# A fused attention and feed-forward kernel on one core: reordered layer head and foot in six local-attention layers, and one rounding moved from VectorE to ScalarE

## The diff under test

Ternary feed-forward: `round_h` on DVE keeps the search for the largest value and the step size; the rounding of the 128x1024 tile itself is now an ACT activation (scale, bias) instead of a DVE tensor_scalar.

```diff
             def round_h(item):                       # DVE
                 dve.wait_ge(h_ready[item.seq], item.this)
                 largest(1, item, h[item.seq][:])
-                round_row(1, item, h[item.seq][:])
+            def round_h(item):                       # ACT
+                seq = item.seq
+                act.wait_ge(steps_made[1][seq], item.this)
+                act.activation(h[seq][:], h[seq][:], ACT.Identity, scale=steps[1][seq][:], bias=plus_round[:])\
+                    .then_inc(rounded[1][seq], 1)
-            pipeline(act, (1, silu_of_gate), (2, copy_xqT), (0, copy_hqT))
+            pipeline(act, (1, silu_of_gate), (2, copy_xqT), (0, round_h), (0, copy_hqT))
```

```diff
 def start(first, second):                            # PE
                     pe.wait_ge(xT_split[first.seq], first.this)
-                    pe.wait_ge(w_lo_done, layer_tiles + 1)
+                    turn_x(second, loads)
+                    pe.wait_ge(w_lo_done, weights)
                     query_or_key(0, first)
                     query_or_key(1, first, pairs[1])
...
                     value_half(0, first)
-                    pe.wait_ge(v_copied[first.seq], first.before * 2 + 1)
+                    pe.wait_ge(xT_split[second.seq], second.this)
+                    pe.wait_ge(cos_done[0][first.seq], first.this)
+                    query_or_key(0, second)
+                    pe.wait_ge(v_copied[first.seq], v_half)
                     value_half(1, first)
-                    turn_x(second, loads)
-                    turn_q(first)
+                    pe.wait_ge(cos_done[1][first.seq], first.this)
+                    turn_q(first, 1)
+                    pe.wait_ge(v_copied[first.seq], v_whole)
+                    value_half(0, second)
 def start(first, second):                            # DVE
+                    split_xT(second)
                     dve.wait_ge(tables_scaled, all_scaled)
-                    for i in range(2):
-                        times_sin(i, first, None, pairs[i])
-                        times_cos(i, first, None, pairs[i])
-                        sum_squares(i, first)
-                    split_xT(second)
+                    times_sin(0, first, None)
+                    times_cos(0, first, None)
+                    sum_squares(0, first)
+                    times_sin(1, first, None, pairs[1])
+                    sum_squares(1, first, first_key_sq)
+                    times_cos(1, first, None, pairs[1])
+                    add_first_keys(first)
 def start(first, second):                            # ACT
-                    for i in range(2):
-                        square(i, first, None, pairs[i])
-                        seed_norms(i, first)
+                    copy_xT(second)
+                    square(0, first, None)
+                    square_first_keys(first)
                     copy_values(0, first)
+                    seed_norms(0, first)
+                    seed_norms(1, first)
+                    square(0, second, first)
                     copy_values(1, first)
-                    copy_xT(second)
                     act.wait_ge(wo_lo_done, layer + 1)
-                    copy_qT(first, None)
+                    copy_qT(first, None, pairs[1])
                     mix_values(first)
+                    copy_values(0, second)
```

```diff
 def step(previous, item, following, second):         # DVE, attention
                     lower_scores(item, 1, last)
+                    if not following:
+                        second_tile = dve.snap(layer_tiles + 1)
+                        statistics(second_tile, dve.snap(layer_tiles + 2))
+                        normalise(second_tile, dve.snap(layer_tiles + 2))
                     values_out(item, last)
...
                 def start(before, this):             # DVE, feed-forward
-                    add_output(last_item)
+                    pass
...
-                    if following is not None:
+                    first, last = isinstance(t, int) and t == 0, following is None
+                    if not (first or last):
                         statistics(this, following)
...
+                            if f == FORDER[3] and first:
+                                add_output(last_item)
-                            dve.tensor_tensor(hidden_lo[0:FS, f - 1:f + 1, :], hidden[0:FS, f - 1:f + 1, :],
+                            dve.tensor_tensor(hidden_lo[g][0:FS], hidden[0:FS, f - 1:f + 1, :],
```

More of the change, by code:

```diff
@@ L606, in bit_feed_forward @@
         half_power = sb("half_power", [P, 1])
-        minus_round = sb("minus_round", [P, 1])
+        plus_round, minus_round = [sb(f"{sign}_round", [P, 1]) for sign in ("plus", "minus")]
         epsilon = sb("epsilon", [P, 1])
@@ L651, in _ @@
             pool.memset(ones[:], 1.0).then_inc(consts_made, 1)
+            pool.memset(plus_round[:], ROUND).then_inc(consts_made, 1)
             pool.memset(minus_round[:], -ROUND).then_inc(consts_made, 1)
-            pool.wait_ge(consts_made, 4)
+            pool.wait_ge(consts_made, 5)
             start_counts(pool, factored)
@@ L673, in _ @@
             start_counts(dve, moments_ready, xn_ready, peaked, unit_made, steps_made, h_ready, added)
-            start_counts(dve, rounded)
+            start_counts(dve, rounded[0])
             start_counts(dve, added)
@@ L752, in _ @@
             start_counts(act, xqT_copied, silu_done, hqT_copied)
+            start_counts(act, rounded[1])
             def silu_of_gate(item):
@@ L774, in copy_hqT @@
                                ACT.Identity, bias=minus_round[:]).then_inc(hqT_copied[seq], 1)
-            act.wait_ge(consts_made, 4)
-            pipeline(act, (1, silu_of_gate), (2, copy_xqT), (0, copy_hqT))
+            act.wait_ge(consts_made, 5)
+            pipeline(act, (1, silu_of_gate), (2, copy_xqT), (0, round_h), (0, copy_hqT))
         @block.tensor
@@ L782, in _ @@
             start_counts(pe, xT_ready, gate_ready, up_ready, hT_ready, down_ready)
-            pe.wait_ge(consts_made, 4)
+            pe.wait_ge(consts_made, 5)
             pe.wait_ge(setup, 1)
@@ L889, in local_layers @@
         rden = sb("rden", [P, HEADS])
+        probs_at = nc.sbuf_base
         probs = sb("probs", [P, 2, HALF, P])
@@ L897, in local_layers @@
         stage = probs[:, 0].rearrange("p i n -> p (i n)")[:, 0:SPLIT]
+        first_key_sq = probs[:, 1].rearrange("p i n -> p (i n)").rearrange("p (h d) -> p h d", d=HD)
         stats = [sb(f"stats{s}", [P, 6]) for s in range(SEQS)]
@@ L909, in local_layers @@
         hidden = gate
-        hidden_hi, hidden_lo = [nc.alloc_sbuf_tensor_at(f"hidden_{part}", [P, FCH, SEQS * P], F32R, offset=at)
-                                for part, at in (("hi", probsT_at), ("lo", oT_at))]
+        hidden_hi = nc.alloc_sbuf_tensor_at("hidden_hi", [P, FCH, SEQS * P], F32R, offset=probsT_at)
+        pair_bytes = 2 * SEQS * P * 4
+        hidden_lo = [nc.alloc_sbuf_tensor_at(f"hidden_lo{g}", [P, 2, SEQS * P], F32R, offset=at)
+                     for g, at in enumerate((probs_at + 3 * pair_bytes, oT_at, oT_at + pair_bytes))]
         pairs = [ctx.enter_context(nc.psum_tensor(f"pair{g}", [P, 2, 512], F32)) for g in range(3)]
@@ L1003, in feed_forward @@
         def feed_forward(engine, layer_tiles, start, step):
-            start(engine.snap(layer_tiles), engine.snap(layer_tiles + 1))
-            with engine.Fori(0, TILES - 1) as t:
+            first, second, third = [engine.snap(layer_tiles + n) for n in range(3)]
+            start(first, second)
+            step(0, first, second, third)
+            with engine.Fori(1, TILES - 1) as t:
                 before = engine.snap(layer_tiles + t)
@@ L1108, in _ @@
         def _(pool):
-            start_counts(pool, rotated, normed)
+            start_counts(pool, rotated[0], rotated[1][1], normed)
+            start_counts(pool, rotated[1][0])
             start_counts(pool, w_lo_done, counts=2)
@@ L1168, in _, with rotate_tile @@
                 layer_tiles = pool.snap(layer * TILES + 1)
-                with pool.Fori(0, TILES) as t:
-                    before = pool.snap(layer_tiles + t)
+                def rotate_tile(t, before, adds_first_keys=True):
                     this = pool.snap(before + 1)
@@ L1180, in _ @@
                         refine_norms(1, seq, norms_before)
-                        add_rotated(1, seq, this)
+                        if seq or adds_first_keys:
+                            add_rotated(1, seq, this)
                         scale_by_norms(1, seq, this, norms)
+                rotate_tile(0, layer_tiles, adds_first_keys=False)
+                with pool.Fori(1, TILES) as t:
+                    rotate_tile(t, pool.snap(layer_tiles + t))
                 def inverse_stds(before, this):
@@ L1191, in start @@
                     inverse_stds(before, this)
+                    second = pool.snap(this + 1)
                     pool.wait_ge(w1_hi_done, layer + 1)
@@ L1197, in start @@
```

(52 more changed lines are left out.)

## The program it belongs to

```python
# ternary feed-forward: rows are rounded to 255 steps before each product
def _act_quant(x):
    scale = 127.0 / jnp.clip(jnp.max(jnp.abs(x), axis=-1, keepdims=True), 1e-05)
    xq = jnp.clip(jnp.round(x * scale), -128.0, 127.0) / scale
    return x + jax.lax.stop_gradient(xq - x)
gate = jax.nn.silu(_bitlinear(x, w_gate)); up = _bitlinear(x, w_up)      # 256 -> 1024
return _bitlinear(gate * up, w_down)                                     # 1024 -> 256

# one of DEPTH = 6 layers (16 heads of 64, windows of 64 tokens)
def attn_layer(x, Wqkv, qs, ksc, Wo):
    q, k, v = split_heads(x @ Wqkv)                  # shift_tokens(x) goes in
    q = l2norm(q) * qs; k = l2norm(k) * ksc
    q = q * cos * scale + rotate_half(q) * sin * scale
    k = k * cos * inv + rotate_half(k) * sin * inv
    return merge_heads(local_attention(q, k, v)) @ Wo
def ffn_layer(x, g, bln, W1, b1, W2, b2):
    xn = (x - mu) / jnp.sqrt(var + 1e-05) * g + bln
    a, gate = jnp.split(xn @ W1 + b1, 2, -1)
    return a * jax.nn.gelu(gate, approximate=False) @ W2 + b2
```

## Baseline

| what | value |
|---|---|
| time, median of 3 runs | 3388.46 us (3383.43 to 3389.48) |
| the profiled execution's own time | 3387.09 us |
| its span in the profile | 3384.7 us |
| PE busy | 3039.9 us, 90% of the span |
| DVE busy | 2243.6 us, 66% |
| ACT busy | 1711.4 us, 51% |
| POOL busy | 1339.1 us, 40% |
| mean granted clock of TensorE | 0.967 |

### One profiled run, no edit

The page is one execution under the profiler, slowest core; times in us unless marked ns, Lnnn a source line. Parts: engine busy times, 40 slices in busy tenths (PEclk is TensorE's granted clock), DMA queues, the critical chain, the costliest instruction groups (busy, mean ns, idle before and its releaser), DMA issues. The chain is left out here.

```text
span 3384.7 us, 81161 instructions
## 1 busy us (share of the span) xinstructions
PE 3039.9 (90%) x31028; PEld 2634.8 (78%) x31036; DVE 2243.6 (66%) x3551; ACT 1711.4 (51%) x2714; POOL 1339.1 (40%) x1693
## 2 busy tenths in 40 slices
PE   6757969999989999989999899999899999899997
PEld 5635848888978888978888888879788889688886
DVE  5696747776667766567775577765677665676764
ACT  3534535555545555545555455555455555454553
POOL 1011344444244444244443344442444443444432
PEclk8888979999999999999999999999999999999998
DMA  3000010001210001210002200011100011100022
GB/s 127 0 37 2 16 46 20 21 20 34 61 48 20 21 21 52 58 34 18 21 19 64 62 21 20 18 37 56 52 20 21 19 52 47 44 21 20 19 62 80
DMA packets 87508, 120.81 MB, mean 36 GB/s; under 512 B 12974, under 2 KB 71354, under 8 KB 83642
## 3 DMA queue, kind: packets, MB, share of 16 engines
q1 hardware_dynamic: 74298, 73.62, 7.2%
q10 hardware_dynamic: 12928, 42.91, 5.0%
HBM read 61.30 MB, written 4.19 MB: 19 GB/s over the span
## 5 line engine op out<-in xcount | busy, mean ns | idle before, releaser
L1141 POOL TENSOR_TENSOR rot<-rot,sin_part 128x1024 f32<-128x1024 f32 x192 | 457.2, 2381 | 537.1 <-DVE rot L1248 537.1
L1148 POOL TENSOR_TENSOR rot<-rot,inverse 128x1024 f32<-128x1024 f32 x192 | 365.6, 1904 | 21.3
L1488 ACT ACTIVATE probs<-probs 128x1024 f32<-128x1024 f32 x192 | 203.3, 1059 | 333.7 <-DVE probs L1272 333.7
L1641 PE MATMUL pair<-wqkv_hi,x_hi 128*128 128x512 f32 x768 | 324.3, 422 | 46.1 <-issue 38.1
L1750 PE MATMUL pair<-x_hi,w_hi 128*114 128x256 f32 (+1 forms) x1152 | 331.2, 287 | 10.2 <-DVE x_lo L1382 10.1
L1752 PE MATMUL pair<-x_hi,w_lo 128*114 128x256 f32 (+1 forms) x1152 | 326.5, 283 | 0.0
L1751 PE MATMUL pair<-x_lo,w_hi 128*114 128x256 f32 (+1 forms) x1152 | 325.5, 283 | 0.0
L1439 ACT ACTIVATE work<-pair 128x1024 f32<-128x1024 f32 x192 | 195.2, 1017 | 228.2 <-PE pair L1643 228.2
L1643 PE MATMUL pair<-wqkv_hi,x_lo 128*128 128x512 f32 x768 | 305.6, 398 | 0.0
L1642 PE MATMUL pair<-wqkv_lo,x_hi 128*128 128x512 f32 x768 | 303.7, 395 | 0.0
L1237 DVE TENSOR_TENSOR sin_part<-pair,layer_tables 128x512 f32<-128x512 f32 x192 | 131.8, 687 | 236.3 <-ACT work L1439 236.3
(11 more groups left out here) (245 smaller groups left out, 9120.5 us busy)
## 6 DMA issues: line engine op xcount, KB each, us to landing
V<-V ACTq DMA_DIRECT2D x96, 260.0 KB, 2.9
probs<-in_attn_w SPq DMA_DIRECT2D x48, 384.0 KB, 3.2
fw<-in_ffn_w ACTq DMA_DIRECT2D x6, 2140.0 KB, 9.0
xs<-stream SPq DMA_DIRECT2D x194, 64.0 KB
xs<-stream SPq DMA_DIRECT2D x194, 63.5 KB
attn_rest<-in_attn_w SPq DMA_DIRECT2D x7, 1152.0 KB, 5.2
layer_tables<-in_rope SPq DMA_DIRECT2D x7, 1024.0 KB, 6.2
xs<-stream SPq DMA_DIRECT2D x194, 0.5 KB
```

The lines of the kernel that those rows point to most:

```text
L1141: pool.tensor_tensor(rot[i][:], rot[i][:], sin_part[i][:], ALU.add).then_inc(rotated[i][seq], 1)
L1148: pool.tensor_tensor(rot[i][:], rot[i][:], inv.to_broadcast([P, HEADS, HD]), ALU.mult)\
L1641: mm(out, hi[:, c, :], w_hi[:, c, :], start=(c == 0), stop=False)
```

## A guess before measuring

It took DVE's pace to bound the ternary feed-forward, PE's wait for copied values the heads, and DVE's late normalisation the foot. 9 + 53 + 20 = 82 us saved gave 3307 us, range 3288 to 3332 us.

## Measured

Run time went down by 1.3%.

The changed kernel takes 3340.82 us (median of four runs, 3335.56 to 3345.57) against 3386.14 us before (3383.43 to 3389.48): 45 us less, a ratio of 0.9865 with a 95% interval of 0.9847 to 0.9884. The forecast was 3307 us with a range of 3288 to 3332 us, so the direction held and the size did not: the gain is a little over half of the 82 us that were expected.

What follows compares the result with a forecast made beforehand.

Steps and rivals of the forecast that it cites:

- The foot: Layer foot: tile 1's normalisation moved into DVE's idle time lets PE start 3.3 us earlier, six times: 20 us.
- The heads: Layer heads: second item's query product fills PE's 8.16 us wait, values copied before norms; six heads give 53 us.
- the first scores reach DVE near 973.3 us rather than at 982.09 us, 8.8 us earlier: Layer head: estimate from stacking the durations in the new order; 8.8 us a head, 53 us for six.
- inside that figure: Layer head: PE's first product after the wait, 0.80 us at a lower clock, should mostly vanish, counted within 8.8 us.
- late rows: Heads and feet: a late xs load as possible new wait, eating a layer's 12 us: 3398 us; chance of slower 0.01.
- The ternary part: Ternary feed-forward: rounding taken from DVE saves about 0.67 us an item, 16 items, less a longer hand-over: 9 us.

## Looking back

### Why the direction was right and the size wrong

The main cause of the measured gain of 45 us is that TensorE no longer waits 8.16 us in each of six layer heads for a copy of values that ScalarE had put behind the key's squares and norms: that wait came to 48.9 us in all, and it is gone. Moving the two copies ahead of the norms on ScalarE, with nothing else changed, took the kernel from 3385.3 to 3364.9 us; the whole new head without the other two parts took 3364.2 us, 21 of the 45 us and the largest single part. The foot and the rounding together make the rest, from 3364.2 to 3340.8 us. In the profiled executions the six heads became 29.9 us shorter, the foot with the step behind it 15.1 us, and the way to the first layer 6.7 us.

**The heads: forecast 53 us, got 29.9 us in the trace.** The step that failed is "the first scores reach DVE near 973.3 us rather than at 982.09 us, 8.8 us earlier", with the clock loss "inside that figure". The first scores came 6.5 us earlier in that layer, and 2.7 to 6.5 us in the six. The mechanism was right, the wait was filled; but 8.8 us is the whole wait and a little more, so the forecast left next to nothing for a second wait. There is one: behind the copy stands a chain of VectorE, GpSimd and ScalarE (squares, cosine products, norms, transposes), which the filled head now runs into. TensorE waits 2.8 us for the key's cosine product, since the new order turns the queries into the bank pair from which VectorE still reads the keys, and 1.2 us for the copied keys: 24.1 us in six heads, for which the sum had no term. Unused matmuls put into these waits took 22 us of idle time from TensorE and shortened six heads by 1.6 us, so the chain, not TensorE, sets the length.

Three things make that chain longer than the forecast had it. The first is the 128x16 lower bound on the sums, two short operations a head. In the new head they take 1.35 and 1.34 us, where the same operation takes 0.17 us with GpSimd idle, and each ends within 0.04 us of a GpSimd operation that runs beside it. With the bounds left out and TensorE's waits filled, an undisturbed head took 21.2 us in place of 22.7, about 1.5 us less, 10 us in six: this accounts for some 9 to 10 of the 23 us that are missing. The second is the clock: the forecast had the lower granted clock mostly vanish with the long wait. The lost work fell only from 14.8 to 13.5 us, since a wait of 2.8 us was followed by a granted clock of 0.52 for 3.5 us. Alone this cost little, because a head with no lower clock at all was as long (22.6 to 23.0 us); where the lower clock fell on the first products of a layer, two of the six heads of the profiled execution were 3.1 and 3.9 us longer than the second layer's 22.7 us, some 7 us together. What remains, again some 7 us, no run accounts for. The trace has one candidate of that size: the new head gives VectorE the addition of the key's two parts, and a 128x16 GpSimd step that the key's norm needs takes 1.31 us beside that addition instead of 0.22 us, in all six heads, 6.5 us together. GpSimd's scaling of the keys, and the transpose of the keys behind it, wait for that step. No run took this away alone, so its share is not shown.

**The foot: forecast 20 us, got 15.1 us.** The first part was sized well: tile 1's products start 3.8 us earlier in each layer, where 3.3 us had been forecast. But the next step grew from 13.5 to 14.5-14.9 us. TensorE and VectorE arrived earlier at tile 2, whose rows had not come: they stand in SyncE's list behind a 1,152 KB load that waits for the last output product. With these rows loaded ahead of that weight load the step was 13.4 us again in all layers, though the kernel's time, 3336.1 us, can't be told from 3340.8. The forecast had named late rows as a way to a slower kernel, but gave that no price in the sum.

**The ternary part: forecast 9 us, got about 5 us in the trace.** The pace was right: 5.60 us an item where 6.30 us was read before (6.22 us as a mean of nine items), so moving 0.75 us from VectorE gave about 0.6 us an item. It didn't hold for all 16: the last two roundings came 4.0 us apart before and 4.4 and 4.0 us after, and the first two 5.8 us before and 7.3 us after. From the first multiplication to the last addition it took 92.0 us instead of 97.0 us. No run took this part alone, but the other runs bear it out: the two others without the moved rounding took 97.0 and 97.8 us here, the four others with it 90.3 to 93.3 us, so it is worth 4 to 7 us.

**The range.** It was drawn around a sum whose large term, the heads, counted a removed wait in full. A range that let half of that term come back as other waits would have ended near 3333 us, still short of 3340.8: the foot and the rounding fell short too, by about 5 and 2 to 5 us.

### What to carry to other kernels

A long wait that one engine shows is worth the distance to the second-latest thing it needs, not its own length: follow the other engines' chains through the new order before counting it (here 48.9 us of waits went and the heads became 29.9 us shorter). Look first whether the releasing instruction merely stands late in its engine's list: here two moved calls gave as much time as a restructured head (20 and 21 us). And when a stage gets earlier, follow the loads of the next stage to see whether they can get earlier with it.

### What the runs showed of the hardware

VectorE and GpSimd can hold each other up. In the kernel before, a 128x16 tensor_tensor with both inputs in SBUF took 1.29 us beside GpSimd and 0.17 us with GpSimd idle; timeline of VectorE and GpSimd in the second layer's head:

```profile
960.41 2.34 POOL L1141 TENSOR_TENSOR rot<-rot,sin_part 128x1024 f32<-128x1024 f32 x1 [9.00 <-DVE rot L1248]
...
961.49 1.29 DVE L1261 TENSOR_TENSOR sums<-sums,smallest 128x16 f32<-128x16 f32 x1
...
967.81 0.17 DVE L1261 TENSOR_TENSOR sums<-sums,smallest 128x16 f32<-128x16 f32 x1
```

961.49 and 1.29 make 962.78, 960.41 and 2.34 make 962.75: the small operation ends with the large one. It works the other way too. In the changed kernel the key sum that was moved to VectorE holds up one of GpSimd's 128x16 steps; timeline of both:

```profile
959.41 1.23 DVE L1277 TENSOR_TENSOR rot<-rot,sin_part 128x1024 f32<-128x1024 f32 x1
...
959.41 1.31 POOL L1150 TENSOR_TENSOR newton<-three,newton 128x16 f32<-128x16 f32 x1
...
960.79 0.22 POOL L1152 TENSOR_TENSOR inverse<-inverse,newton 128x16 f32<-128x16 f32 x1
```

The step takes 1.31 us beside the sum and 0.22 us elsewhere. Reductions were not held up: with the bounds left out and the waits filled, one that started at 946.18 took 1.21 us beside GpSimd's addition of 2.40 us from 946.35, as long as any other of its kind. The Trainium skill, in "SBUF — State Buffer", section "Who interferes with whom", says that a VectorE instruction with two SBUF inputs contends with a GpSimd instruction that reads SBUF, and that a reduction on trn2 never contends. These traces agree with both. The Trainium skill, on the same page, section "SBUF: two separate sides", says that the one that starts first gets the shared port pair for its whole length. The first pair of rows agrees, with GpSimd 1.08 us ahead; in the second pair both start at 959.41, so it shows no order.

The other point is where the lower clock falls. In the second layer's head TensorE's granted clock was at its lower level behind the 8.16 us wait before, behind a 2.8 us wait after, and, with that wait cut to 1.1 us by leaving out the lower bounds, still later on the scores. Shortening a wait moved the stretch, it didn't remove it. Filled with matmuls, three heads of six kept 1.00 throughout, and four of six with the bounds left out too. But a wait of 2.8 us was not always followed by the lower level: with the new head alone, one of six heads had that wait unfilled and still kept 1.00 throughout.
